# Cross-attention scores woven into the query projection, and one VectorE addition moved ahead, in a fused decoder layer

## The chip, the cores and the metric

The kernel runs on one core of a Trainium2 chip. The metric is the device time of one execution in microseconds, the median of the runs shown. The core has five engines that run their own lists of instructions in order and meet only at semaphores: TensorE (PE, with its weight loads as PEld), VectorE (DVE), ScalarE (ACT), GpSimd (POOL) and SyncE (SP), which issues the transfers.

## What is computed

The reference is one decoder layer in three stages. Stage A is an attention over features with a residual and a layer norm. Stage B, in which the change lies, is this (cut to what matters):

```python
ln_out = _ln(hidden_states, ln_w, ln_b)
q  = _ln(_fp8_linear(ln_out, wq, ...).reshape(b, s, g, hpg, d))    # 4 batches, 512 rows, 8 groups, 2 heads, 128
k  = _ln(_fp8_linear(ln_out, wk, ...)); v = _fp8_linear(ln_out, wv, ...)
core = _gqa(q, k, v)                                               # 512 keys
qx = _ln(_fp8_linear(ln_out, wqx, ...))
kx, vx = split(einsum(cond, w_kv_x)); kx = _ln(kx)
xout = _gqa(qx, kx, vx)                                            # 64 keys
out = einsum(_div_clamp_fp8(concat(core, xout), proj_smooth), wproj) * (proj_in_scale * proj_w_scale)
```

Stage C is a gated feed-forward layer with ternary weights.

## The kernel before

Stage B is a loop over 32 pairs: 8 head groups g times 4 batches b, n = 4g + b. Each pair has four steps st of 128 query rows, T = 4n + st. No planner sets the order: each engine has a hand-written `pair(g, b, first, last)` that writes its own list, and counted semaphores join them. The work is pipelined over pairs: while pair n's scores, softmax and products run, the projections of pair n + 1 are made (`proj_q`, line 540, bank P0; `proj_kv`, bank P1), one quarter in each step.

TensorE in one step: two score products (L634), then by step some of the projection for pair n + 1 (L536), the value products of the step before (`av`, L592 and L598), transposes of probabilities (L680), transposes of normalised queries (`turn_q`, L571, through bank MB), and the output projection of two steps before (`project_out`, L612, bank P0). At the end of step 0 of each pair come the cross-attention scores of the whole pair: eight products of 64 columns into bank MB (L716), between `proj_kv(n + 1, 0)`, or `kvx` in odd pairs, and `proj_q(n + 1, 0)`. In odd pairs `proj_kv(n + 1, 0)` stands between the scores and `proj_q`. Early in step 1, straight behind its own score products, TensorE transposes the cross-attention probabilities px (L647). Each f32 product is issued by TensorE as two weight loads and two matmuls, so L716 has 16 of each in a pair.

VectorE ends step 0 with the cross-attention softmax: it waits for `xs_made`, takes the maxima (L1393), subtracts them into px (L1395, which sets `xs_sub`), waits for ScalarE's exponential (L1037, `xexp_done`), sums, inverts and multiplies (L1399, L1401, L1403, which sets `px_scaled`), then makes the statistics of the next pair's first rows (`head_stats`). In every step it also takes score maxima (L1354), scales probabilities (L1219, `pr_scaled`), rounds the output terms (`round_terms`, L1225 to L1235) and adds an output row block to x1 (`accumulate`, L1239, `acc_done`, which frees P0).

ScalarE in step 0 takes, in this order, the exponential of px (waits `xs_sub`), the copy of the projected queries from P0 (`raw_kv`: waits `proj_q_made`, sets `raw_out`) and the copy of the projected keys and values from P1 (`kv_copy`: sets `kv_out`). TensorE's next `proj_kv` writes P1 again and so waits for `kv_out`.

The ternary weights of stage C are made in groups 2 to 6 in the free time of ScalarE and VectorE; VectorE's part, a clip (L1331), stands at the end of step 2 for b = 1, 2 and 3, and at the end of some steps 0.

Of the kernel before, what the change touches and what calls it, by code (L numbers as in the profile page):

```python
# [25 lines left out]
P = 128  # L26
NB = 4
S = 512
D = 512
KT = D // P  # L30
ST = S // P
NG = 8
SC = 64
# [7 lines left out]
Q, QX, K, V = range(4)  # L41
# [29 lines left out]
def build(nc, a, out):  # L71
    ctx = ExitStack()
    with ctx:
# [7 lines left out]
        OB, P0, P1, MB, S0, S1, T0, T1 = bank  # L81
# [6 lines left out]
        identf = sb(ctx, "identf", [P, P])  # L88
# [59 lines left out]
        XQ = sb(stageAB, "XQ", [P, NB, 4, KT, S], BF16)  # L148
# [255 lines left out]
        def _(pe):  # L404
# [135 lines left out]
            def proj_q(n, j):  # L540
                for i, c in enumerate((Q, QX)):
                    if n % NB == 0 and j == 0:
                        pe.wait_ge(s["wl_ready"], 6 * (n // NB) + 2 * (i + 1))
                    ins = project(P0[:, 256 * i:256 * i + 256], c, n, j)
                ins.then_inc(s["proj_q_made"], 1)

            def proj_kv(n, part):
                if 3 * n + part:
                    pe.wait_ge(s["kv_out"], 3 * n + part)
                if n % NB == 0 and part == 0:  # L550
                    pe.wait_ge(s["wl_ready"], 6 * (n // NB) + 6)
                if part == 0:
                    if n < NB:
                        pe.wait_ge(s["xq_ready"], KT * (n + 1))
                    pe.wait_ge(s["kvx_out"], n // 2 + 1)
                    if n >= 2:
                        pe.wait_ge(s["kxt_out"], (n - 1) // 2 + 1)
                for i, j in enumerate(KVPART[part]):
                    for c, lo in ((K, 0), (V, P)):
                        ins = project(P1[:, 256 * i + lo:256 * i + lo + P], c, n, j)  # L560
                ins.then_inc(s["proj_kv_made"], 1)
# [58 lines left out]
            def pair(g, b, first, last):  # L620
                n = 4 * g + b
                nxt = not (last and b == 3)
                for st in range(ST):
                    T = 4 * n + st
                    if T == 0:
                        pe.wait_ge(s["yA_added"], ST * NB)
                    if st == 0:
                        pe.wait_ge(s["kt_out"], n + 1)
                    for h in range(2):
                        if T:  # L630
                            pe.wait_ge(s["exp_done"], 2 * T + (h - 1))
                        if h == 0:
                            pe.wait_ge(s["qt_out"], 4 * n + st + 1)
                        mm(SB_[h][:], qT[:, h, st * P:(st + 1) * P], kT[:, :], start=True, stop=True).then_inc(s["scores_made"], 1)  # L634

                    if T in XTURN:
                        pe.wait_ge(s["pt_out"], 2 * T)
                        turn_xn(NB - 1, XTURN[T], T1)
                    if n == TT - 1 and st in (1, 2):
                        if st == 1:  # L640
                            pe.wait_ge(s["xs_sub"], TT)
                        turn_x(st - 1, st - 1)
                    if st == 1:
                        pe.wait_ge(s["px_scaled"], n + 1)
                        pe.wait_ge(s["pt_out"], 2 * T - 1)
                        for t in range(ST):
                            ins = nc.tensor.transpose(T0[:, t * P:(t + 1) * P], px[:, t, :, :].rearrange("p h c -> p (h c)"), identf[:])  # L647
                        ins.then_inc(s["pxt_made"], 1)

                    def next_proj():  # L650
                        if T >= 3:
                            pe.wait_ge(s["acc_done"], T - 2)
                        if st < 3:
                            proj_kv(n + 1, st)
                        pe.wait_ge(s["raw_out"], 4 * n + 4 + st)
                        proj_q(n + 1, st)

                    if nxt and st in (1, 3):
                        next_proj()
                    if T:  # L660
                        av(T - 1)
                    if nxt and st == 2:
                        next_proj()
                    if nxt and st == 3:
                        pe.wait_ge(s["qt_out"], 4 * n + 4 + 2)
                        turn_k(n + 1)
                    if st == 0 and T >= 2:
                        pe.wait_ge(s["acc_done"], T - 2)
                        pe.wait_ge(s["raw_out"], 4 * n + 4)
                        project_out(T - 2)  # L670
                    for h in range(2):
                        pe.wait_ge(s["pr_scaled"], 2 * T + h + 1)
                        if st == 1 and h == 0:
                            pe.wait_ge(s["pxt_out"], n + 1)
                        elif h == 1 and T in XTURN:
                            pe.wait_ge(s["xA_out"], 4 * (KT * (NB - 1) + XTURN[T] + 1))
                        elif T:
                            pe.wait_ge(s["pt_out"], 2 * T + (h - 1))
                        for t in range(ST):
                            ins = nc.tensor.transpose(TB_[h][:, t * P:(t + 1) * P], pr[:, h, t * P:(t + 1) * P], identf[:])  # L680
                        ins.then_inc(s["pt_made"], 1)
                        if h == 0 and st == 0:
                            pe.wait_ge(s["qt_out"], 4 * n + 3)
                            turn_q(n, 3)
                        if h == 0 and st in (1, 2) and nxt:
                            if st == 1:
                                pe.wait_ge(s["xs_sub"], n + 1)
                            else:
                                pe.wait_ge(s["qt_out"], 4 * n + 4 + 1)
                            turn_q(n + 1, st - 1)  # L690
                    if st == 2 and nxt and b % 2:
                        turn_kx(n + 1)
                    if st and T >= 2:
                        if b == 0 and st == 2:
                            pe.wait_ge(s["wp_ready"], g + 1)
                        if T >= 3:
                            pe.wait_ge(s["acc_done"], T - 2)
                        pe.wait_ge(s["raw_out"], 4 * n + 4 + (st + 1 if nxt else 0))
                        project_out(T - 2)
                    if st == 3 and nxt:  # L700
                        pe.wait_ge(s["kt_out"], n + 2)
                        turn_q(n + 1, 2)
                    if st == 0:
                        if nxt:
                            if b % 2:
                                pe.wait_ge(s["kv_out"], 3 * n + 3)
                                if b == 3:
                                    pe.wait_ge(s["wkx_loaded"], 16 * g + 32)
                                kvx((n + 1) // 2)
                            else:  # L710
                                proj_kv(n + 1, 0)
                        pe.wait_ge(s["qt_out"], 4 * n + 4)
                        pe.wait_ge(s["kxt_out"], n // 2 + 1)
                        for t in range(ST):
                            for h in range(2):
                                ins = mm(MB[:, (t * 2 + h) * SC:(t * 2 + h + 1) * SC], qT[:, 2 + h, t * P:(t + 1) * P],  # L716
                                         kxT[:, (b % 2) * SC:(b % 2 + 1) * SC], start=True, stop=True)
                        ins.then_inc(s["xs_made"], 1)
                        if nxt:
                            if b % 2:  # L720
                                proj_kv(n + 1, 0)
                            if T >= 2:
                                pe.wait_ge(s["acc_done"], T - 1)
                            pe.wait_ge(s["raw_out"], 4 * n + 4)
                            proj_q(n + 1, 0)

            for b in range(NB):
                pair(0, b, True, False)
# [373 lines left out]
        def _(dve):  # L1102
# [242 lines left out]
            def pair(g, b, first, last):  # L1345
                n = 4 * g + b
                nxt = not (last and b == 3)
                for st in range(ST):
# [14 lines left out]
                        quant_last(*ROUND[T, 1])  # L1363
                    if nxt and st in (1, 3):
                        head_stats(n + 1, st, (b + 1) % 2)
                    if T:
                        round_terms(T - 1)
                    if (T, 2) in ROUND:
# [15 lines left out]
                    if b < 3 and not last and st == 3:  # L1384
                        split_low(3 * (g + 1) + b, 0)
                    if st == 0:
                        if T >= 2:
                            accumulate(T - 2, (4 * b - 2) % 16)
                        if b and not last:
                            split_low(3 * (g + 1) + b - 1, 1)  # L1390
                        dve.wait_ge(s["xs_made"], n + 1)
# [234 lines left out]
```

## Time and profile before

| | |
|---|---|
| median of 3 runs | 1812.97 us (1812.79 to 1813.16) |
| the profiled execution, its own time | 1810.02 us |
| its span, first to last instruction | 1807.7 us |
| granted TensorE clock, mean | 0.998 |
| busy share: PE, PEld, DVE, ACT, POOL | 97%, 69%, 78%, 62%, 15% |
| stage B, first to last L716 block | 345.5 to 1586 us |

Times in rows are microseconds from the start of the span, unless marked ns. A row of a timeline gives start, length, engine, line, operation, what it writes and reads, and a count where like neighbours are merged; idle time before it and what ended that stand in brackets. Matmuls are pipelined: what a matmul costs in a stream is the distance from its start to the next start, not its length.

### The profile page before, as it was taken

Reading aid. Unit: us, or ns where it says so; the run is one execution under the profiler, and the core shown is the slowest. Engines: PE = TensorE matmul, PEld = TensorE weight load, DVE = VectorE, ACT = ScalarE, POOL = GpSimd, SP = SyncE. Lnnn points to the kernel's source line nnn. Section 1 sums busy time; section 2 is a strip of 40 time slices with the busy share of each in tenths; the row PEclk is TensorE's granted clock in tenths of the full one; section 3 lists DMA queues with packets and bytes.
Section 4 is the critical chain, followed back from the end, with each engine's and each line's share of the span. In section 5 each row is a group of like instructions: output and inputs, shape, how many; then the busy total and the mean of one; then the engine's idle time right before and its main releaser. Section 6 shows DMA issues by size and latency. Waiting matters only on the chain.

```text
span 1807.7 us, 32021 instructions
## 1 busy us (share of the span) xinstructions
PE 1746.5 (97%) x10933; PEld 1238.5 (69%) x11048; DVE 1410.3 (78%) x4581; ACT 1126.1 (62%) x2570; POOL 271.6 (15%) x429
## 2 busy tenths in 40 slices
PE   9999999888999999999999999999999999989997
PEld 4444445666887787777777787787778778755554
DVE  1243526689889887888888888888888888879996
ACT  1141415476777776677777667767767766557776
POOL 0000000211111111111111111111111112101111
PEclk9999999999999999999999999999999999999999
DMA  7000000111212120121112112111210112000000
GB/s 268 24 1 24 0 1 25 36 36 37 84 59 81 62 96 5 51 73 36 32 42 73 38 36 73 36 43 30 75 41 19 61 54 84 13 1 19 24 24 30
DMA packets 45599, 83.35 MB, mean 46 GB/s; under 512 B 3584, under 2 KB 22528, under 8 KB 45056
## 3 DMA queue, kind: packets, MB, share of 16 engines
q1 hardware_dynamic: 45440, 81.31, 13.7%
q8 instruction: 90, 1.47, 0.4%
q14 instruction: 69, 0.57, 0.1%
HBM read 69.77 MB, written 10.49 MB: 44 GB/s over the span
## 4 chain that ended last, share of the span: by engine, by line
PE 72%; DVE 11%; issue 9%; ACT 5%; POOL 2%; DMA 0%; POOLq 0%; ACTq 0%
PE bank L536 16%; PE bank L592 10%; PE bank L634 8%; PE bank L680 5%; PE bank L612 4%; PE bank L716 3%; PE bank L410 3%; PE bank L496 3%; PE bank L470 3%; PE bank L458 3%; PE bank L488 3%; PE bank L598 3%; PE bank L571 3%; PE bank L437 2%; PE bank L565 1%
## 5 line engine op out<-in xcount | busy, mean ns | idle before, releaser
L978 ACT ACTIVATE pr<-bank,nmx 128x512 f32<-128x512 f32 x256 | 174.6, 690 | 137.1 <-DVE nmx L1354 135.8
L536 PE MATMUL bank<-wqs,XQ 128*128 128x256 f16 x2048 | 245.1, 273 | 4.7 <-DVE x L1239 4.7
L592 PE MATMUL bank<-prT,KV 128*128 128x256 f32 x1024 | 243.4, 381 | 0.0
L634 PE MATMUL bank<-kT,qT 128*128 128x512 f32 x512 | 240.9, 593 | 0.9 <-issue 0.9
L536 PEld LDWEIGHTS bank<-wqs,XQ 128*128 128x128 bf16 x2048 | 197.0, 98 | 43.3 <-DVE x L1239 11.8
L592 PEld LDWEIGHTS bank<-prT,KV 128*128 128x128 f32 x1024 | 190.3, 191 | 50.4 <-issue 22.0
L1524 POOL TENSOR_TENSOR rdev<-gvar,cst 128x7 f32<-128x7 f32 x128 | 191.2, 1493 | 10.0
L1522 POOL TENSOR_TENSOR gvar<-mvB,geps 128x7 f32<-128x7 f32 x128 | 29.2, 228 | 1075.3 <-DVE mvB L1199 1068.3
L966 ACT ACTIVATE yb<-bank,rsT 128x128 bf16<-128x128 f32 x512 | 147.0, 378 | 57.0 <-PE bank L598 57.0
L1354 DVE TENSOR_REDUCE nmx<-bank 128x1 f32<-128x512 f32 x256 | 166.5, 680 | 6.2 <-PE bank L634 3.8
L680 PE MATMUL bank<-identf,pr 128*128 128x128 f32 x1024 | 151.5, 276 | 18.8 <-DVE pr L1219 18.2
L799 ACT ACTIVATE prT<-bank 128x512 f32<-128x512 f32 x256 | 154.5, 622 | 8.7 <-PE bank L680 8.6
L680 PEld LDWEIGHTS bank<-identf,pr 128*128 128x128 f32 x1024 | 118.1, 142 | 35.3 <-DVE pr L1219 33.8
L1209 DVE TENSOR_SCALAR nq<-raw,mvB,rdev 128x128 f32<-128x128 f32 x512 | 142.1, 342 | 0.0
L634 PEld LDWEIGHTS bank<-kT,qT 128*128 128x128 f32 x512 | 92.2, 190 | 71.7 <-issue 62.3
L840 ACT ACTIVATE qT<-bank,hlq 128x256 f32<-128x256 f32 x256 | 134.0, 594 | 9.1 <-PE bank L571 9.1
L799 ACT ACTIVATE raw<-bank 128x512 f32<-128x512 f32 x128 | 76.5, 598 | 100.0 <-PE bank L536 53.3
L1219 DVE TENSOR_SCALAR pr<-pr,ri 128x512 f32<-128x512 f32 x256 | 124.5, 486 | 9.1
L536 PE MATMUL bank<-whk,XQ 128*128 128x128 f16 x1024 | 124.6, 219 | 0.0
L536 PE MATMUL bank<-wlk,XQ 128*128 128x128 f16 x1024 | 124.6, 219 | 0.0
L612 PE MATMUL bank<-wp,cq 128*128 128x512 bf16 x418 | 116.0, 379 | 6.2 <-issue 1.1
L1185 DVE BATCH_NORM_STATS2 bnB<-raw 128x6 f32<-128x128 f32 x512 | 110.8, 279 | 13.3 <-ACT raw L799 13.3
(179 smaller groups left out, 3202.1 us busy)
## 6 DMA issues: line engine op xcount, KB each, us to landing
wa<-in_wgu SPq DMA_DIRECT2D x32, 512.0 KB, 3.7
wst<-in_wcat SPq DMA_DIRECT2D x21, 512.0 KB, 4.1
wpst<-in_wproj SPq DMA_DIRECT2D x8, 1024.0 KB, 6.4
wa<-in_wdn SPq DMA_DIRECT2D x16, 512.0 KB, 3.7
xT<-in_xT SPq DMA_DIRECT2D x4, 1024.0 KB, 6.9
wkx<-in_wkvx SPq DMA_DIRECT2D x8, 512.0 KB, 4.9
tern_gu<-wa SPq DMA_DIRECT2D x16, 256.0 KB, 2.0
wgu<-tern_gu SPq DMA_DIRECT2D x2, 2048.0 KB, 7.3
```

Source lines behind the costliest of these rows:

```text
L536: ins = mm(dst, XQ[:, b, c, k, j * P:(j + 1) * P], w, start=(k == 0 and m == 0), stop=(k == KT - 1 and m == 1))
L592: mm(OB[:, 0:2 * P], KV[:, n % 2, t, P:2 * P], prT[:, st % 2, t, :, :].rearrange("p h s -> p (h s)"), start=(t == 0), stop=(t == ST - 1))
L612: ins = mm(P0[:, :], cq[:, T % 2, c * P:(c + 1) * P], wp[:, c, :], start=(c == 0), stop=(c == 3))
L634: mm(SB_[h][:], qT[:, h, st * P:(st + 1) * P], kT[:, :], start=True, stop=True).then_inc(s["scores_made"], 1)
L680: ins = nc.tensor.transpose(TB_[h][:, t * P:(t + 1) * P], pr[:, h, t * P:(t + 1) * P], identf[:])
L799: return act_f(dst, src, ACT.Copy)
L840: ins = act_f(qT[:, 2 * c:2 * c + 2, j * P:(j + 1) * P], MB[:, c * 256:(c + 1) * 256].rearrange("p (h s) -> p h s", h=2), ACT.Identity, sc ...
L966: ins = act_f(yb[:, T % 2, c * P:(c + 1) * P], OB[:, c * P:(c + 1) * P], ACT.Copy, scale=rsT[:, T // 16, c:c + 1])
L978: act_f(pr[:, h, :], SB_[h][:], ACT.Exp, bias=nmx[:, st, h:h + 1], accum_out=su[:, st, h:h + 1]).then_inc(s["exp_done"], 1)
L1209: ins = v.tensor_scalar(nq[:, j % 2, h * P:(h + 1) * P], raw[:, h * P:(h + 1) * P], mvB[:, h, 0:1], rdev[:, h:h + 1], ALU.subtract, ALU.mult)
L1354: v.tensor_reduce(nmx[:, st, h:h + 1], SB_[h][:], AX.X, ALU.max, negate=True).then_inc(s["max_ready"], 1)
L1524: g.tensor_tensor(rdev[:], gvar[:], CPOW, ALU.pow).then_inc(s["stats_ready"], 1)
```

## The change

The new functions of TensorE's list:

```diff
+            def turn_px(n):
+                pe.wait_ge(s["px_scaled"], n + 1)
+                pe.wait_ge(s["pt_out"], 2 * (4 * n + 1) - 1)
+                for t in range(ST):
+                    ins = nc.tensor.transpose(T0[:, t * P:(t + 1) * P], px[:, t, :, :].rearrange("p h c -> p (h c)"), identf[:])
+                ins.then_inc(s["pxt_made"], 1)
+            def score_x(n, u):
+                t, h, half = u // 2, u % 2, n % 2
+                return mm(MB[:, u * SC:(u + 1) * SC], qT[:, 2 + h, t * P:(t + 1) * P], kxT[:, half * SC:(half + 1) * SC],
+                          start=True, stop=True)
+            def scores_x_and_proj_q(n):
+                m, mb = n + 1, (n + 1) % NB
+                for i, c in enumerate((Q, QX)):
+                    if mb == 0:
+                        pe.wait_ge(s["wl_ready"], 6 * (m // NB) + 2 * (i + 1))
+                    for k in range(KT):
+                        ins = score_x(n, KT * i + k)
+                        if i == 1 and k == KT - 1:
+                            ins.then_inc(s["xs_made"], 1)
+                        wh, wl = split_weights(m // NB, c, k)
+                        mm(P0[:, 256 * i:256 * i + 256], XQ[:, mb, c, k, 0:P], wh, start=(k == 0), stop=False)
+                        ins = mm(P0[:, 256 * i:256 * i + 256], XQ[:, mb, c, k, 0:P], wl, start=False, stop=(k == KT - 1))
+                ins.then_inc(s["proj_q_made"], 1)
```

TensorE, steps 1 to 3:

```diff
-                    if st == 1:
-                        pe.wait_ge(s["px_scaled"], n + 1)
-                        pe.wait_ge(s["pt_out"], 2 * T - 1)
...
-                        ins.then_inc(s["pxt_made"], 1)
                     def next_proj():
                         if T >= 3:
                             pe.wait_ge(s["acc_done"], T - 2)
                         if st < 3:
                             proj_kv(n + 1, st)
+                        if st == 1:
+                            turn_px(n)
                         pe.wait_ge(s["raw_out"], 4 * n + 4 + st)
                         proj_q(n + 1, st)
                     if nxt and st in (1, 3):
                         next_proj()
+                    elif st == 1:
+                        turn_px(n)
```

TensorE, end of step 0:

```diff
                         pe.wait_ge(s["kxt_out"], n // 2 + 1)
-                        for t in range(ST):
-                            for h in range(2):
-                                ins = mm(MB[:, (t * 2 + h) * SC:(t * 2 + h + 1) * SC], qT[:, 2 + h, t * P:(t + 1) * P],
-                                         kxT[:, (b % 2) * SC:(b % 2 + 1) * SC], start=True, stop=True)
-                        ins.then_inc(s["xs_made"], 1)
                         if nxt:
-                            if b % 2:
-                                proj_kv(n + 1, 0)
                             if T >= 2:
                                 pe.wait_ge(s["acc_done"], T - 1)
                             pe.wait_ge(s["raw_out"], 4 * n + 4)
-                            proj_q(n + 1, 0)
+                            scores_x_and_proj_q(n)
+                            if b % 2:
+                                proj_kv(n + 1, 0)
+                        else:
+                            for u in range(2 * ST):
+                                ins = score_x(n, u)
+                            ins.then_inc(s["xs_made"], 1)
```

VectorE:

```diff
+                    if st == 0 and T >= 2:
+                        accumulate(T - 2, (4 * b - 2) % 16)
                     if T:
                         round_terms(T - 1)
...
                     if st == 0:
-                        if T >= 2:
-                            accumulate(T - 2, (4 * b - 2) % 16)
                         if b and not last:
                             split_low(3 * (g + 1) + b - 1, 1)
```

Nothing is removed from or added to any engine's arithmetic: the products, their shapes and the transfers are the same.

TensorE at the end of step 0 in an even pair, before (L716 is a cross-attention score product, L536 on wqs a product of the query projection, L634 a self-attention score product of step 1, L647 the transposes of px):

```order
L716 MATMUL bank<-kxT,qT 128x64 [waits kxt_out,qt_out]
L716 MATMUL bank<-kxT,qT 128x64 x7
L536 MATMUL bank<-wqs,XQ 128x256 [waits raw_out,acc_done]
L536 MATMUL bank<-wqs,XQ 128x256 x15
L634 MATMUL bank<-kT,qT 128x512 [waits qt_out,exp_done]
L634 MATMUL bank<-kT,qT 128x512 [waits exp_done]
L647 MATMUL bank<-identf,px 128x128 [waits pt_out,px_scaled]
L647 MATMUL bank<-identf,px 128x128 x3
L536 MATMUL bank<-whk,XQ 128x128 [waits kv_out,acc_done]
```

The same place in the change (L556 for L716, L569 and L570 for L536 on wqs, L660 for L634), its first two of eight like groups:

```order
L556 MATMUL bank<-kxT,qT 128x64 [waits acc_done,raw_out,kxt_out,qt_out]
L569 MATMUL bank<-wqs,XQ 128x256
L570 MATMUL bank<-wqs,XQ 128x256
L556 MATMUL bank<-kxT,qT 128x64
L569 MATMUL bank<-wqs,XQ 128x256
L570 MATMUL bank<-wqs,XQ 128x256
```

Each score product now stands ahead of two projection products, the waits of the projection stand ahead of the first score product, and the last score product has fourteen projection products ahead of it. In odd pairs the sixteen `proj_kv` products that stood between the two kinds stand behind them.

TensorE in step 1 of the change, from the last product of `proj_kv(n + 1, 1)` on (L551 for L647):

```order
L536 MATMUL bank<-wlk,XQ 128x128
L551 MATMUL bank<-identf,px 128x128 [waits pt_out,px_scaled]
L551 MATMUL bank<-identf,px 128x128 x3
L536 MATMUL bank<-wqs,XQ 128x256 [waits raw_out]
L536 MATMUL bank<-wqs,XQ 128x256 x15
```

The 32 products of `proj_kv(n + 1, 1)`, whose first waits for `kv_out`, stood behind the transposes of px and have moved ahead of them.

VectorE in step 0 of the change (L1241 scales probabilities, L1261 is `accumulate`, L1247 to L1257 `round_terms`, L1415 the maxima of the cross-attention scores):

```order
L1241 TENSOR_SCALAR pr<-pr,ri 128x512 [waits dve_own]
L1261 SCALAR_TENSOR_TENSOR x<-bank,pscale,x 128x512 [waits out_made]
L1247 TENSOR_SCALAR yb<-yb 128x512 [waits ob_out]
L1249 TENSOR_SCALAR terms<-yb 128x512 [waits dve_own]
L1251 TENSOR_SCALAR terms<-terms 128x512 [waits dve_own]
L1253 TENSOR_TENSOR terms<-yb,terms 128x512 [waits dve_own]
L1257 TENSOR_TENSOR cq<-terms 128x512 [waits out_made,dve_own]
```

The addition stood behind L1257 before; everything behind it up to the wait for `xs_made` is the same work.

## Rows read from the trace of the kernel before

**Rows 1.** Windows, four pairs: length, busy of PE, PEld, DVE, ACT, POOL, granted clock.
```profile
915.46:1072.50 157.04, 154.44 (x1129) 123.90 (x1139) 139.04 (x497) 111.47 (x271) 27.48 (x32) 1.00 0.15 47
```
**Rows 2.** The chain of work that ended last, 750 to 770 us: start, us, what.
```profile
758.59 1.85 PE bank L716 x16
760.46 0.70 DVE xmx L1393
761.18 0.70 DVE px L1395
761.90 0.64 ACT px L1037
...
764.27 0.66 PE bank L647 x4
```
**Rows 3.** Timeline of TensorE, step 0 to 1 of pair 10 (even).
```profile
758.42 2.00 PE L716 MATMUL bank<-kxT,qT 128*128 128x64 f32 x16
760.25 1.91 PE L536 MATMUL bank<-wqs,XQ 128*128 128x256 f16 x16
762.00 1.88 PE L634 MATMUL bank<-kT,qT 128*128 128x512 f32 x4
...
766.55 1.91 PE L536 MATMUL bank<-wqs,XQ 128*128 128x256 f16 x16
```
**Rows 4.** Timeline of TensorE, the same place in pair 11 (odd).
```profile
798.71 1.89 PE L716 MATMUL bank<-kxT,qT 128*128 128x64 f32 x16
...
803.22 1.88 PE L634 MATMUL bank<-kT,qT 128*128 128x512 f32 x4
804.94 0.60 PE L647 MATMUL bank<-identf,px 128*128 128x128 f32 x4
...
807.16 1.91 PE L536 MATMUL bank<-wqs,XQ 128*128 128x256 f16 x16
```
**Rows 5.** TensorE: into the block of L716, its first two; durations (ns: least, median, most).
```profile
758.37 0.22 PE L536 MATMUL bank<-wlk,XQ 128*128 128x128 f16 x1
...
798.71 0.33 PE L716 MATMUL bank<-kxT,qT 128*128 128x64 f32 x2
...
L716 PE MATMUL bank<-kxT,qT x512: 219/275/323, 345.5 to 1586.2; 128*128 128x64 f32 x171
```
**Rows 6.** Timeline of ScalarE, step 0 of pair 10, then of pair 11.
```profile
762.44 0.58 ACT L799 ACTIVATE raw<-bank 128x512 f32<-128x512 f32 x1
762.92 0.38 ACT L799 ACTIVATE KV<-bank 128x256 f32<-128x256 f32 x1
...
802.09 0.63 ACT L1037 ACTIVATE px<-px 128x512 f32<-128x512 f32 x1 [2.46 <-DVE px L1395]
```
**Rows 7.** VectorE scaling probabilities in step 1, and TensorE's transposes, pairs 10 and 11.
```profile
769.04 0.49 DVE L1219 TENSOR_SCALAR pr<-pr,ri 128x512 f32<-128x512 f32 x1
...
770.47 0.60 PE L680 MATMUL bank<-identf,pr 128*128 128x128 f32 x4
...
809.74 0.49 DVE L1219 TENSOR_SCALAR pr<-pr,ri 128x512 f32<-128x512 f32 x1
...
811.08 0.60 PE L680 MATMUL bank<-identf,pr 128*128 128x128 f32 x4
```
**Rows 8.** VectorE's addition in step 3, and TensorE's projection behind it, pairs 10 and 11.
```profile
781.49 0.40 DVE L1331 TENSOR_SCALAR wa<-wa 128x1024 bf16<-128x1024 bf16 x1
781.80 0.75 DVE L1239 SCALAR_TENSOR_TENSOR x<-bank,pscale,x 128x512 f32<-128x512 f32 x1
...
783.06 1.91 PE L536 MATMUL bank<-wqs,XQ 128*128 128x256 f16 x16
...
822.40 0.74 DVE L1239 SCALAR_TENSOR_TENSOR x<-bank,pscale,x 128x512 f32<-128x512 f32 x1
...
823.78 1.91 PE L536 MATMUL bank<-wqs,XQ 128*128 128x256 f16 x16
```
**Rows 9.** Waits: engine, line, waited for, us in total, times, longest us.
```profile
PE bank L680 <- DVE pr L1219: 18.2, 15, 2.4
```

More of the change, by code:

```diff
@@ L642, in pair @@
                         turn_x(st - 1, st - 1)
-                    if st == 1:
-                        pe.wait_ge(s["px_scaled"], n + 1)
-                        pe.wait_ge(s["pt_out"], 2 * T - 1)
-                        for t in range(ST):
-                            ins = nc.tensor.transpose(T0[:, t * P:(t + 1) * P], px[:, t, :, :].rearrange("p h c -> p (h c)"), identf[:])
-                        ins.then_inc(s["pxt_made"], 1)
                     def next_proj():
@@ L713, in pair @@
                         pe.wait_ge(s["kxt_out"], n // 2 + 1)
-                        for t in range(ST):
-                            for h in range(2):
-                                ins = mm(MB[:, (t * 2 + h) * SC:(t * 2 + h + 1) * SC], qT[:, 2 + h, t * P:(t + 1) * P],
-                                         kxT[:, (b % 2) * SC:(b % 2 + 1) * SC], start=True, stop=True)
-                        ins.then_inc(s["xs_made"], 1)
                         if nxt:
-                            if b % 2:
-                                proj_kv(n + 1, 0)
                             if T >= 2:
```

## Prediction

> **What bounds the kernel.** I read the windows first. Over four pairs of stage B TensorE is busy for 154.4 of 157.0 us at the full clock, VectorE for 139.0, ScalarE for 111.5 [rows 1]. A busy TensorE is not one at its peak, so I then read the timeline for distances between starts. A projection product on wqs costs 0.109 us (16 from 760.25 to 762.00), a cross-attention score product 0.114 (16 matmuls from 758.42 to 760.25), though it has a quarter of the columns [rows 3]. Something other than its columns paces it. Two rows say what: the first L716 starts 0.05 behind a projection matmul, and the first two L716 of pair 11 start 0.33 - 0.275 = 0.055 apart [rows 5]. So a product of 64 columns takes 0.056, and the f32 load of its successor stretches that to 0.112 when it has only such a product to ride on, and to nothing when it has a wide one.
>
> Then the chain of waits. In pair 10 it runs L716, VectorE's maxima, the subtraction, ScalarE's exponential, VectorE again, and TensorE's transposes of px [rows 2]. **The last cross-attention score is already on the path**: VectorE starts 760.46 and TensorE's transposes start 764.27, behind self-attention scores that began at 762.00 and take 1.72 (803.22 to 804.94) [rows 2 to 4]. TensorE stood for 0.55 there. And VectorE, at 139 of 157 us, can catch up little once it is late.
>
> **Part 1, products interleaved: what TensorE saves.** A group is two f32 matmuls and two wide ones. I price it 0.056 (first f32, its successor's load having begun early), 0.112 (second f32, whose load still holds the next), and 2 x 0.109: 0.386, eight groups 3.09, plus about 0.05 for the restart behind the wait in even pairs. Before, block and projection took 3.58 (758.42 to 762.00) [rows 3], so an even pair saves 0.44. In pair 11 the stretch from 798.71 to 803.22 is 4.51 [rows 4] and becomes 3.09 + 0.89 for the 16 products of `proj_kv` (0.056 each, a 32nd of the 1.78 between the transposes and 766.55 [rows 3]): it saves 0.53. Taken alone, over 31 pairs that is some 15 us faster.
>
> No row shows f32 and f16 products alternating, so I bound it. At best the group costs what its columns cost, 2 x 0.056 + 2 x 0.109 = 0.330; at worst nothing rides and it stays at 2 x 0.114 + 2 x 0.109, about 0.45. I take 0.386, as both kinds of crossing it is made of stand in the rows. The page "TensorE: Matmul & The Clock Gate" of the Trainium skill (Part 3, what overlaps and what doesn't) says that a weight load overlaps matmuls in flight only when it targets another row group; all products here fill the array, so by that rule the group would stay at 0.45. The wide products speak against it: their loads cost nothing visible in 0.109 [rows 3].
>
> **Part 1, what it delays.** The last score product started one distance ahead of 760.25, at 1.72 behind the block's start; now it starts at 3.14 - 0.33 = 2.81. In pair 11 it was at 1.62 and goes to 2.76. So `xs_made` comes 1.1 us later in both kinds. VectorE was already waiting for it, so everything behind is late by 1.1: the subtraction, ScalarE's px, its copy of raw, its copy of KV that sets `kv_out`, px itself.
>
> **Part 2, transposes of px behind `proj_kv(n + 1, 1)`.** This hides px, but puts forward a product that waits for `kv_out`, which sits behind ScalarE's px. Pair 10: KV was copied by 762.92 + 0.38 = 763.30 [rows 6]; now 764.40, seen by TensorE at 764.45. TensorE is through with its scores at 758.42 + 3.14 + 1.72 = 763.28. It stands for 1.17. Then products and transposes, 2.28 in either order (764.27 to 766.55, px being ready at 765.4), bring it to 766.7 against 766.55 [rows 3]: 0.15 slower. Pair 11: ScalarE's px started at 802.09 [rows 6], now 803.23; KV is done 1.40 later (761.90 to 763.30), so TensorE goes on at 804.68, having been free at 798.71 + 3.09 + 0.89 + 1.72 = 804.41. It reaches the projection 2.22 later (804.94 to 807.16 [rows 4]), at 806.90: 0.25 faster. Queued behind the waiting product are the whole rest of step 1 and, through `proj_q`, ScalarE's next copies. **So at this point the saving is gone.**
>
> **What VectorE's delay costs after that.** Step 1: the first scaled probabilities were ready at 769.53, now about 770.65; TensorE wants them at 770.47 + 0.15 = 770.62: nothing to speak of. In pair 11, 810.23 becomes 811.40 while TensorE comes at 811.08 - 0.25 = 810.83: it stands for 0.57 and is 0.32 later than before [rows 7]. Step 3: `proj_q` waits for the addition that frees P0. It ended at 782.54 and 823.14 [rows 8]; VectorE shows no idle time between px and there that could absorb 1.1 us, save what GpSimd makes it wait whenever it comes. Now 783.67 against TensorE's 783.06 + 0.2, and 824.31 against 823.78 + 0.32. The pairs end 0.60 and 0.53 later. Later still ScalarE's output copy, which waits for TensorE, lets VectorE catch up, so each pair starts afresh. Where no ternary clip stands ahead of that addition (0.31 [rows 8]), the step 3 wait falls away and I take 0.30.
>
> **Part 3, the addition ahead of the rounding.** It costs 0.74 [rows 8] wherever it stands. It frees P0 before TensorE now asks for it, ahead of the first score; behind the rounding it would come too late for that. The rounded terms come up to 0.7 later and are used a step later. I cost it at nothing; its cover is that step, and without it at most 0.7 a pair would show.
>
> **The sum.** 15 pairs have the clip ahead (b = 1, 2, 3 of groups 2 to 6): 5 x 0.60 + 10 x 0.53 = 8.3. Thirteen ordinary ones: 3.9. Pairs 0, 1 and 30, where VectorE already holds TensorE (18.2 us in 15 waits, up to 2.4 each [rows 9]), I take at 0.8, between nothing and the whole delay: 2.4. Pair 31 is as before. Together +14.6 on the profiled 1810.0, or 1824.6; the median stands 3.0 above the profiled execution, so **1827.6**.
>
> At 0.330 a group the last score is 0.65 to 0.75 late; the same walk gives +0.15 for pairs with the clip, -0.1 for others, +0.5 for the three: 2.5 us, 1815. At 0.45 it is 1.6 late: 1.03, 0.7 and 1.3 give 28, or 1841.
>
> **Rivals.** *Faster.* The delay stays where it arises: VectorE makes it good before steps 1 and 3 ask. Then only the walk up to the projection counts; at 0.330 a group that is -0.34 in even and -0.66 in odd pairs, about -14 us: 1799. It decides at step 1 of odd pairs, where the scaled probabilities were there 0.85 ahead of TensorE (810.23 against 811.08 [rows 7]): delay and gain together must stay under that, and 0.75 + 0.66 don't. VectorE's load speaks against it, the wide products' free loads for its group price. *No change*: 0.330 with the delay, or 0.386 without it (+0.15 and -0.25, 1811 to 1815). *Slower still*: no riding at all, 1841. *The change does not do what it says*: the addition still comes late for the block. It stands straight behind the scaling, with TensorE's transposes and `proj_kv` or `kvx` ahead of the block, so I give that no chance of its own.
>
> **How the numbers follow.** A measurement of this kernel can tell about 0.2%, 3.6 us. My walk, with its spread in group price, 0.60; slower still 0.10; no change 0.18; faster 0.12. Slower by over 0.2% is 0.70. The range, 1809 to 1838, leaves out most of the faster case and the far end of the slower.
>
> **What would show it.** In the profile after: the first wide product to the next score product 0.218, a group 0.386; VectorE's maxima 1.1 us later behind the block's start; TensorE idle for 1.2 us in even pairs behind L660, released by ScalarE's KV; the wait for px gone; a wait of 0.5 for scaled probabilities in step 1 of odd pairs; waits of 0.2 to 0.4 for the addition in step 3. I am wrong if `kv_out` is there when the scores end, or if pairs grow shorter than the 39.3 us of now (157.0 / 4).

## The result, and the profile after

The change is slower. The median of four runs is 1831.66 us (1827.20 to 1832.88), against 1812.88 us (1809.48 to 1813.16) for the kernel before: a ratio of 1.0103, 95% interval 1.0082 to 1.0125. The prediction was 1827.6, with a range of 1809 to 1838. The profiled execution took 1832.88 us with a span of 1830.6.

The windows over pairs 14 to 17, from the first score product of pair 14 to that of pair 18, answer to [rows 1] (length, busy of PE, PEld, DVE, ACT, POOL, clock):

```profile
928.89:1087.95 159.06, 154.06 (x1129) 122.36 (x1139) 137.91 (x496) 110.73 (x271) 27.16 (x32) 1.00 0.15 47
```

Four pairs take 159.06 us where they took 157.04, and TensorE's idle time in them is 5.0 instead of 2.6. Every pair of the steady part shows it: over the 27 pairs 2 to 29 without pair 8, the starts of the score blocks stand 39.73 us apart on average, where it was 39.22. That is 13.9 us over these pairs.

The timeline of TensorE in pair 10, answering to [rows 3]:

```profile
769.84 0.43 PE L556 MATMUL bank<-kxT,qT 128*128 128x64 f32 x2
770.11 0.27 PE L569 MATMUL bank<-wqs,XQ 128*128 128x256 f16 x1
770.21 0.27 PE L570 MATMUL bank<-wqs,XQ 128*128 128x256 f16 x1
770.32 0.33 PE L556 MATMUL bank<-kxT,qT 128*128 128x64 f32 x2
...
770.71 0.33 PE L556 MATMUL bank<-kxT,qT 128*128 128x64 f32 x2
...
773.04 1.88 PE L660 MATMUL bank<-kT,qT 128*128 128x512 f32 x4
...
776.01 0.22 PE L536 MATMUL bank<-whk,XQ 128*128 128x128 f16 x1 [1.08 <-ACT KV L821]
...
777.79 0.61 PE L551 MATMUL bank<-identf,px 128*128 128x128 f32 x4
778.24 1.91 PE L536 MATMUL bank<-wqs,XQ 128*128 128x256 f16 x16
```

Read the starts. A group of one score and two wide products takes 0.39 (770.32 to 770.71). Block and projection take 3.20 (769.84 to 773.04) where they took 3.58. So the interleaving does what it was made for. Then the self-attention scores run, and TensorE stands 1.08 us for ScalarE's copy of KV.

The reason stands in the chain of waits of the same stretch, answering to [rows 2]:

```profile
772.82 0.18 PE bank L556 x2
773.02 0.70 DVE xmx L1415
773.75 0.70 DVE px L1417
774.48 0.64 ACT px L1059
775.14 0.70 DVE su L1421
...
776.10 0.69 DVE px L1425
776.79 0.78 DVE bnB L1207 x4
...
778.61 1.49 POOL rdev L1546
...
780.47 1.02 DVE nq L1231 x4
781.60 0.48 DVE pr L1241
```

VectorE's maxima start 3.18 behind the block's start (773.02 - 769.84) where they started 2.04 behind it (760.46 - 758.42). The chain no longer goes back to TensorE behind px, as before: it stays on VectorE through GpSimd and on to the scaled probabilities. ScalarE's copies sit behind its px, answering to [rows 6]:

```profile
774.48 0.63 ACT L1059 ACTIVATE px<-px 128x512 f32<-128x512 f32 x1 [4.21 <-DVE px L1417]
775.01 0.58 ACT L821 ACTIVATE raw<-bank 128x512 f32<-128x512 f32 x1
775.49 0.38 ACT L821 ACTIVATE KV<-bank 128x256 f32<-128x256 f32 x1
```

In the odd pair 11, whose block starts at 810.66, TensorE meets both waits, the one for KV and the one for the scaled probabilities, answering to [rows 4, 7]:

```profile
810.66 0.33 PE L556 MATMUL bank<-kxT,qT 128*128 128x64 f32 x2
...
814.65 1.94 PE L660 MATMUL bank<-kT,qT 128*128 128x512 f32 x4
816.86 0.22 PE L536 MATMUL bank<-whk,XQ 128*128 128x128 f16 x1 [0.27 <-ACT KV L821]
...
819.09 1.91 PE L536 MATMUL bank<-wqs,XQ 128*128 128x256 f16 x16
...
823.38 0.65 PE L703 MATMUL bank<-identf,pr 128*128 128x128 f32 x4 [0.21 <-DVE pr L1241]
```

And in step 3 of pair 10 the addition, answering to [rows 8], holds the projection, whose first weight load stands for it:

```profile
794.20 0.75 DVE L1261 SCALAR_TENSOR_TENSOR x<-bank,pscale,x 128x512 f32<-128x512 f32 x1
...
794.99 0.11 PEld L536 LDWEIGHTS bank<-wqs,XQ 128*128 128x128 bf16 x2 [0.87 <-DVE x L1261]
```

The span grew by 22.9 us, more than the 18.8 of the medians, because 3.75 of it lie ahead of the first score block (349.28 against 345.53), where the instruction lists are the same. In that execution the clock was at its lower level for part of the time there. The windows show 0.96 and 0.65 granted (the third number from the right):

```profile
300.00:345.50 45.50, 41.44 (x212) 24.15 (x210) 25.57 (x100) 15.50 (x38) 10.25 (x18) 0.96 0.12 37
345.50:349.30 3.80, 3.54 (x29) 3.48 (x29) 0.76 (x3) 2.02 (x4) 0.00 (x0) 0.65 0.00 0
```

The lower clock came ahead of TensorE's stand of 2.4 us in that stretch, as the self-attention scores just before it show, first in the profile before, then after:

```profile
338.92 1.96 PE L634 MATMUL bank<-kT,qT 128*128 128x512 f32 x4 [0.92 <-issue]
```

```profile
339.71 3.65 PE L660 MATMUL bank<-kT,qT 128*128 128x512 f32 x4 [0.92 <-issue]
```

Profiles of experiments below start their first block anywhere from 345.3 to 351.3, so such differences are not the change's. For that reason the experiments are also compared by the windows over pairs 14 to 17.

### The profile page after: what moved, and what is told of

It reads as the page before. It is cut to its first block, busy times and chain, and to the rows that moved or that the text cites. A ratio compares the mean times of both kernels' runs of the same rounds, so it can differ in the third digit from the quotient of the medians.

```text
span 1830.6 us, 32021 instructions
## 1 busy us (share of the span) xinstructions
PE 1749.1 (96%) x10933; PEld 1232.1 (67%) x11048; DVE 1402.4 (77%) x4581; ACT 1121.5 (61%) x2570; POOL 268.6 (15%) x429
## 4 chain that ended last, share of the span: by engine, by line
PE 62%; DVE 18%; issue 10%; ACT 5%; POOL 4%; DMA 0%; POOLq 0%; ACTq 0%
PE bank L536 9%; PE bank L618 8%; PE bank L660 6%; PE bank L703 5%; PE bank L638 4%; PE bank L410 3%; PE bank L496 3%; PE bank L470 3%; PE bank L488 3%; PE bank L458 3%; PE bank L556 3%; PE bank L597 2%; PE bank L624 2%; PE bank L437 2%; DVE nq L1231 2%
## 5 line engine op out<-in xcount | busy, mean ns | idle before, releaser
L660 PE MATMUL bank<-kT,qT 128*128 128x512 f32 x512 | 243.5, 598 | 0.9 <-issue 0.9
L536 PE MATMUL bank<-wqs,XQ 128*128 128x256 f16 x1552 | 186.5, 274 | 5.3 <-DVE x L1261 5.1
L536 PEld LDWEIGHTS bank<-wqs,XQ 128*128 128x128 bf16 x1552 | 149.1, 98 | 43.2 <-DVE x L1261 26.4
L536 PE MATMUL bank<-whk,XQ 128*128 128x128 f16 x1024 | 125.4, 220 | 21.1 <-ACT KV L821 21.1
L660 PEld LDWEIGHTS bank<-kT,qT 128*128 128x128 f32 x512 | 92.8, 192 | 72.2 <-issue 62.9
L1241 DVE TENSOR_SCALAR pr<-pr,ri 128x512 f32<-128x512 f32 x256 | 124.5, 486 | 9.1
L536 PEld LDWEIGHTS bank<-whk,XQ 128*128 128x128 bf16 x1024 | 100.2, 98 | 46.1 <-issue 43.7
L536 PE MATMUL bank<-wlk,XQ 128*128 128x128 f16 x1024 | 125.4, 220 | 0.0
```

The lines of the kernel that those rows point to most:

```text
L536: ins = mm(dst, XQ[:, b, c, k, j * P:(j + 1) * P], w, start=(k == 0 and m == 0), stop=(k == KT - 1 and m == 1))
```

## The experiments

All of them start from the changed kernel. "Four pairs" is the length of the window over pairs 14 to 17. Each ratio is to executions of the kernel before made together with that kernel; their medians lie between 1812.2 and 1814.9, so a ratio is not quite the quotient of the two medians of the table.

| kernel | median us | ratio to before (95%) | four pairs |
|---|---|---|---|
| before | 1812.88 | | 157.04 |
| the change | 1831.66 | 1.0103 (1.0082 to 1.0125) | 159.06 |
| e1_scores_apart | 1804.21 | 0.9955 (0.9942 to 0.9968) | 155.69 |
| e2_px_first | 1858.93 | 1.0245 (1.0215 to 1.0274) | 160.93 |
| e3_add_behind | 1859.05 | 1.0258 (1.0234 to 1.0283) | 162.90 |
| e4_copies_first | 1831.08 | 1.0104 (1.0082 to 1.0127) | 159.06 |
| e5_first_half | 1808.30 | 0.9979 (0.9970 to 0.9988) | 156.06 |
| e6_delay_only | 1848.89 | 1.0202 (1.0188 to 1.0216) | 161.32 |
| e7_odd_only | 1802.30 | 0.9948 (0.9935 to 0.9960) | 155.53 |
| e8_apart_add_behind | 1803.96 | 0.9962 (0.9949 to 0.9975) | 155.84 |
| e9_room_woven | 1791.64 | 0.9888 (0.9868 to 0.9909) | 154.32 |
| e10_room_apart | 1798.01 | 0.9923 (0.9906 to 0.9939) | 155.71 |

### Each part undone

**e1_scores_apart** undoes the interleaving alone:

```diff
+                        for u in range(2 * ST):
+                            ins = score_x(n, u)
+                        ins.then_inc(s["xs_made"], 1)
                         if nxt:
+                            if b % 2:
+                                proj_kv(n + 1, 0)
...
-                            scores_x_and_proj_q(n)
-                            if b % 2:
-                                proj_kv(n + 1, 0)
+                            proj_q(n + 1, 0)
```

> The change with its interleaving undone: scores in one block again, odd pairs with proj_kv between them and the projection; the transposes of px stay behind proj_kv(n + 1, 1) and the addition stays ahead of the rounding. My theory (what costs is that the last score comes 1.1 us later): kv_out comes 0.4 us before TensorE is through with its scores in even pairs, px is ready by the end of the 32 products, so the 0.55 us wait for px of even pairs goes and nothing takes its place: 15 x 0.55 = 8 us faster than the kernel before, about 1805. Rival (the new order of step 1 itself costs, since proj_kv now waits for ScalarE's copy): 1813 or more, with TensorE idle behind the self-attention scores.

Measured 1804.21, a ratio of 0.9955: faster than the kernel before. The timeline of TensorE in an even pair:

```profile
756.38 1.99 PE L556 MATMUL bank<-kxT,qT 128*128 128x64 f32 x16
758.21 1.91 PE L536 MATMUL bank<-wqs,XQ 128*128 128x256 f16 x16
759.96 1.88 PE L660 MATMUL bank<-kT,qT 128*128 128x512 f32 x4
...
763.47 0.60 PE L551 MATMUL bank<-identf,px 128*128 128x128 f32 x4
```

From 759.96 to 763.47 are 3.51 us, just the self-attention scores (1.72) and 32 products (1.79). There is no wait for KV and none for px. The new order of step 1 is a gain of 0.6 us in each even pair (pair 10 takes 39.68 from block to block, where it took 40.29). It is the interleaving that costs, and it costs more than it shows against the kernel before: 27 us.

**e2_px_first** puts the transposes of px back ahead of `proj_kv(n + 1, 1)`:

```diff
+                    if st == 1:
+                        turn_px(n)
                     def next_proj():
...
-                        if st == 1:
-                            turn_px(n)
...
-                    elif st == 1:
-                        turn_px(n)
```

> The change with the transposes of px back ahead of proj_kv(n + 1, 1). Theory (lateness of the last score): TensorE waits 2.1 us for px in even pairs and 1.1 in odd ones instead of 1.2 and 0.3 for the copy of KV; some of it is time in which it would have waited for scaled probabilities anyway: about 0.35 a pair worse than the change, 1839 to 1845. Rival (the order of step 1 is what costs): faster than the change, near 1813.

Measured 1858.93. The direction was right and the size was not: over the four pairs of the window, where the clock was full, it is 1.87 us above the change, 0.47 a pair. The rest is another effect, in the timeline of pair 18 and the window over it:

```profile
1104.87 0.66 PE L551 MATMUL bank<-identf,px 128*128 128x128 f32 x4 [1.92 <-DVE px L1424]
...
1107.98 2.28 PE L536 MATMUL bank<-wqs,XQ 128*128 128x256 f16 x12
```

```profile
1104.00:1110.00 6.00, 5.13 (x48) 4.62 (x49) 5.20 (x22) 1.93 (x5) 1.68 (x2) 0.72 0.00 0
```

TensorE stood 1.92 us for px, and behind that the granted clock fell to the lower of its two levels (1.2 instead of 2.4 GHz) for part of the stretch: a mean of 0.72 over six us. The same stand in pair 14 left the clock full, and the whole pairs, 14 and then 18, show what the lower clock costs:

```profile
943.93 0.66 PE L551 MATMUL bank<-identf,px 128*128 128x128 f32 x4 [1.92 <-DVE px L1424]
```

```profile
936.93:978.36 41.43, 38.41 (x275) 30.51 (x273) 35.65 (x127) 29.47 (x71) 6.94 (x8) 1.00 0.10 33
1097.86:1140.94 43.08, 40.06 (x275) 31.78 (x273) 35.76 (x127) 29.46 (x71) 6.87 (x8) 0.96 0.10 32
```

That is 1.6 us a pair. The stand of 1.92 us comes in 16 even pairs of this profile; the clock fell behind ten of them and stayed full behind six. Ten times 1.6 us is 16 of the 29 us by which the way from the first to the last score block is longer than in the change. The mean clock of the whole execution was 0.987.

**e3_add_behind** puts the addition back behind the rounding, the interleaving kept:

```diff
-                    if st == 0 and T >= 2:
-                        accumulate(T - 2, (4 * b - 2) % 16)
                     if T:
                         round_terms(T - 1)
...
                     if st == 0:
+                        if T >= 2:
+                            accumulate(T - 2, (4 * b - 2) % 16)
```

> The change with the addition of step 0 back behind the rounding. Now the first score waits for it: 0.7 us a pair at the block's start (VectorE ended it at 759.1 in pair 10 before, the block could start at 758.4), and all behind shifts: 20 us over the change, 1850. If the move of the addition is worth nothing: 1832.

Measured 1859.05, 27 us over the change and 0.96 a pair in the window. The waits of TensorE between 450 and 1540 us name it:

```profile
PE bank L536 <- ACT KV L821: 18.7, 27, 1.1
PE bank L556 <- DVE x L1261: 14.9, 14, 1.7
```

The first score product waits up to 1.7 us for the addition, more than the 0.7 that I read off pair 10. **e8_apart_add_behind** takes e1 and puts the addition back in the same way (the same diff):

> The kernel before with only the transposes of px moved behind proj_kv(n + 1, 1): scores apart, the addition back behind the rounding. Theory: the addition's place is worth nothing without the interleaving, since the projection asks for P0 only behind the scores: within 2 us of e1_scores_apart, 1804. If e1's gain came from the addition, 1813.

Measured 1803.96. It is the kernel before with px's transposes moved and nothing else. So the addition's place is worth next to nothing when the scores stand apart (0.15 us in four pairs, no difference in the medians), and what e1 gains comes from the place of px's transposes. The third part of the change only pays for what the first part asks.

### Lateness against saving

**e6_delay_only** places the scores in one block behind the projection. The loads ride no better than before; only the last score is late:

```diff
                     for k in range(KT):
-                        ins = score_x(n, KT * i + k)
-                        if i == 1 and k == KT - 1:
-                            ins.then_inc(s["xs_made"], 1)
...
                 ins.then_inc(s["proj_q_made"], 1)
+                for u in range(2 * ST):
+                    ins = score_x(n, u)
+                ins.then_inc(s["xs_made"], 1)
```

> The change with the scores in one block behind the query projection: no weight load is hidden better than before, and the last score comes 1.75 us later than before. This is lateness alone. My walk gives +0.8 (even) and +0.5 (odd) at the projection of step 1, +1.0 for scaled probabilities and up to +1.15 at the addition of step 3: 32 us over the kernel before, 1845. If lateness costs little and something else in the change is slow, 1810 to 1820.

Measured 1848.89, and 1.07 us a pair in the window over the kernel before. From the first to the last score block it takes 1272.2 us, where the kernel before takes 1238.9: 33.3 us more, and the walk gave 32. (Another 5.8 us of this profile lie ahead of the first block.) So lateness, 1.75 us of it, costs about what the walk gives, though e6 also has the gain of px's transposes in it: over e1, which has that gain and no lateness, it is 1.41 a pair.

**e5_first_half** keeps the interleaving but has all eight scores ahead of the first eight wide products:

```diff
                     for k in range(KT):
-                        ins = score_x(n, KT * i + k)
-                        if i == 1 and k == KT - 1:
-                            ins.then_inc(s["xs_made"], 1)
                         wh, wl = split_weights(m // NB, c, k)
+                        if i == 0:
+                            score_x(n, 2 * k)
                         mm(P0[:, 256 * i:256 * i + 256], XQ[:, mb, c, k, 0:P], wh, start=(k == 0), stop=False)
+                        if i == 0:
+                            ins = score_x(n, 2 * k + 1)
+                            if k == KT - 1:
+                                ins.then_inc(s["xs_made"], 1)
```

> The change, but the eight scores stand one by one ahead of the eight products of the projection's first half (Q), instead of one ahead of each two of both halves. The saving on TensorE is the same (0.056 + 0.112 for each score), but the last score starts 2.0 us behind the block's start in odd pairs instead of 2.76. Theory (saving against lateness): 0.35 us late instead of 1.1, of which some 0.3 a pair of the saving survives: about 1804. Rival (interleaving itself harms, wherever the last score stands): near the change's 1831.

Measured 1808.30, 0.9979: faster than before, by less than I expected. Interleaving in itself does no harm. The block and the projection take 3.21 us in pair 10, as in the change, but the last score product starts 2.11 us behind the block's start instead of 2.87. It is worth 23 us to have the last of the same eight products 0.76 us earlier. But e5 is no better than e1 with its scores apart: in even pairs TensorE still stands 0.32 us for KV, and pair 10 takes 40.09 us against e1's 39.68.

**e7_odd_only** uses e5's order in odd pairs and e1's in even ones:

```diff
+                        if b % 2 == 0 or not nxt:
+                            for u in range(2 * ST):
+                                ins = score_x(n, u)
+                            ins.then_inc(s["xs_made"], 1)
                         if nxt:
...
+                            if b % 2:
+                                scores_x_and_proj_q(n)
+                                proj_kv(n + 1, 0)
+                            else:
+                                proj_q(n + 1, 0)
```

> Scores in one block in even pairs (as in e1_scores_apart) and one ahead of each product of the first half of the projection in odd pairs (as in e5_first_half). Theory: even pairs keep their 0.6 us gain, odd pairs gain 0.2 to 0.35, since there the scores stand ahead of proj_kv as well: about 1800, 3 to 5 us under e1_scores_apart. Rival (odd pairs gain nothing, VectorE being as late as TensorE is early): 1804.

Measured 1802.30, 0.9948 (0.9935 to 0.9960), the lowest median of the kernels that compute the whole reference. Four pairs take 155.53 against e1's 155.69: odd pairs gain under 0.1 each, less than the 0.2 to 0.35 expected. That the medians of e1 and e7 differ is not shown, since their intervals overlap.

### Which wall

**e4_copies_first** has ScalarE copy raw and KV ahead of its exponential of px:

```diff
+                        if nxt:
+                            raw_kv(n + 1, 0, (b + 1) % 2)
                         act.wait_ge(s["xs_sub"], n + 1)
                         act_f(px[:, :, :, :], px[:, :, :, :], ACT.Exp).then_inc(s["xexp_done"], 1)
-                        if nxt:
-                            raw_kv(n + 1, 0, (b + 1) % 2)
```

> The change with ScalarE's copies of raw and KV ahead of its exponential of px in step 0. kv_out then no longer hangs on the last score, and TensorE's 21 us of waits for KV go. Theory (VectorE's lateness is the second wall behind the first): they come back as waits for scaled probabilities in step 1 and for the addition in step 3, 1828 to 1834. Rival (the wait for KV is the whole cost): 20 us faster than the change, near 1811.

Measured 1831.08: no difference, and four pairs take 159.06 us in both. The waits of TensorE between 450 and 1540 us, first of the change, then of e4:

```profile
PE bank L536 <- ACT KV L821: 19.0, 28, 1.1
PE bank L703 <- DVE pr L1241: 9.0, 21, 1.1
```

```profile
PE bank L703 <- DVE pr L1241: 23.3, 35, 1.1
```

The wait for KV, the largest one that the change brought, is gone, and 14.3 us of it came back at the scaled probabilities of VectorE. A wait that is taken away was not the bound if another stands right behind it.

**e9_room_woven** and **e10_room_apart** give VectorE room instead. In e4 and in e1 VectorE's sum, reciprocal and multiplication of px are left out, so the cross-attention probabilities are not normalised:

```diff
-                        own.do(v.tensor_reduce(su[:, :, 2:4], px[:, :, :, :], AX.X, ALU.add))
-                        own.sync()
-                        own.do(v.reciprocal(rix[:], su[:, :, 2:4]))
-                        own.sync()
-                        v.tensor_tensor(px[:].rearrange("p t h s -> p (t h) s"), px[:].rearrange("p t h s -> p (t h) s"),
-                                        rix[:].rearrange("p t h -> p (t h)").unsqueeze(2).to_broadcast([P, 2 * ST, SC]),
-                                        ALU.mult).then_inc(s["px_scaled"], 1)
+                        v.memset(rix[:], 1.0).then_inc(s["px_scaled"], 1)
```

> e4_copies_first (the change, ScalarE's copies ahead of its exponential of px) with VectorE's sum, reciprocal and multiplication of px left out, so that the cross-attention probabilities are not normalised: VectorE has 1.6 us more room behind the last score, and that is more than the 1.1 us by which it is late. Theory (both walls down, only TensorE's saving is left): 0.4 us a pair faster than the same with the scores apart (e10_room_apart), 12 us, about 1788. Rival (the woven products themselves or something unseen cost time): as slow as e10_room_apart or slower.

> e1_scores_apart with the same three VectorE instructions left out: the base for e9_room_woven. TensorE hardly waits for VectorE there, so the 1.6 us a pair are worth little: 1798 to 1803.

Measured 1791.64 and 1798.01: woven is 6.4 us faster than apart. The windows over pairs 14 to 17, first e9, then e10:

```profile
913.04:1067.36 154.32, 152.50 (x1129) 122.73 (x1139) 132.32 (x488) 111.72 (x271) 27.20 (x32) 1.00 0.16 48
```

```profile
912.25:1067.96 155.71, 153.88 (x1129) 123.85 (x1139) 133.43 (x488) 111.44 (x271) 27.19 (x32) 1.00 0.15 48
```

That is 0.35 a pair, near the 0.4 expected. So TensorE's saving is real, and it turns into time once VectorE has 5.6 us more room in four pairs (132.32 busy against 137.91). With the scores apart the same room is worth nothing there (155.71 against e1's 155.69). The two kernels differ in one thing more, since e9 has ScalarE's copies first and e10 has not; but between 450 and 1540 us TensorE of e10 never waits for ScalarE, so the place of the copies takes no wait off it. The medians show only half of the 12 us expected. In the profiles, pair 0 (49.5 us against 47.3) and pair 8 (44.8 against 42.6) were longer in e9, and both had the lower clock for longer (0.95 against 0.98 granted in pair 0, 0.92 against 0.96 in pair 8). Why is open.

## Why the prediction held, and where a term missed

- **The group at 0.386 us**: 0.39 measured, so both bounds, 0.330 and 0.45, are out. The page "TensorE: Matmul & The Clock Gate" of the Trainium skill (Part 3, what overlaps and what doesn't) says that a weight load overlaps matmuls in flight only when its row group differs. The trace does not agree: with the group at 0.45, as the prediction worked it out by that rule, block and projection would still take 3.6 us, and they take 3.2.
- **The last score 1.1 us late**: VectorE's maxima start 1.14 us later behind the block's start in pair 10.
- **The wait for KV**: 1.17 forecast in even pairs. The row shows 1.08 of idle time; by starts it is 1.25 (773.04 + 1.72 = 774.76 to 776.01). So the projection of step 1 comes 8.40 behind the block's start in pair 10 (778.24 - 769.84), where it was 8.13 (766.55 - 758.42): 0.27 later, not 0.15. In odd pairs I forecast a wait of 0.27 and the projection 0.25 earlier than before. It comes at 819.09 - 810.66 = 8.43, where it was 807.16 - 798.71 = 8.45: only 0.02 earlier. This term was mis-sized, for two reasons. I let TensorE go on 0.05 behind the end of ScalarE's copy; the rows show 0.14 (775.49 + 0.38 to 776.01). And in pair 11 the copy of KV ends 1.53 behind the start of ScalarE's px (815.19 to 816.72), where I took the 1.40 of pair 10.
- **Scaled probabilities in step 1**: +0.32 forecast for pair 11, and 12.72 against 12.37 behind the block's start, +0.35. TensorE was to wait 0.57 for them and waited 0.38 by starts: it came later than forecast, and VectorE came when it was forecast. So the mis-sized term ahead of it cost nothing in the sum of odd pairs, which is luck. In pair 10 no wait was forecast, and none is shown.
- **The addition in step 3**: pair 10 was to stand 0.60 later from there on, pair 11 0.53. The distance between blocks grew from 40.29 to 40.82 (+0.53) and from 38.84 to 39.36 (+0.52).
- **The sum**: the 15 pairs with the clip were forecast at 8.3 us and grew by 8.5. The 13 without it were taken at 0.30 each, 3.9 together, and grew by 7.7, so this term was too small. The even ones grew by 0.30 to 0.32, as forecast, but for pairs 4 (0.52) and 8. The odd pairs 3, 5 and 7 grew by 0.54, although nothing waits for the addition there: their scaled probabilities come 0.48 later behind the block's start in step 1 (12.71 against 12.23 in pair 5). Pair 29 grew by 1.06. The three unusual pairs (0, 1 and 30) were forecast at 2.4 together and grew by 1.7, 0.3 and 1.0. All together this is 19.2 us where 14.6 was forecast, and the medians grew by 18.8. Pair 8 grew by 2.3: TensorE stood longer there for VectorE's normalisation, and the granted clock over the pair was 0.96, where it was 1.00 before. The stand in the profile before, then after:

```profile
708.31 0.63 PE L577 MATMUL bank<-identf,kn 128*128 128x128 f32 x4 [3.20 <-DVE nq L1209]
```

```profile
718.41 0.82 PE L603 MATMUL bank<-identf,kn 128*128 128x128 f32 x4 [4.48 <-DVE nq L1231]
```

- **The addition ahead of the rounding costs nothing**: right as a cost (e1 against e8). I also wrote that it would be needed, and e3 shows that its old place costs 27 us with the interleaving.
- **The rivals**: "faster" asked that VectorE absorb the delay, and e4 and e6 say that it can't. "The change does not do what it says" is out, by the start of the block.

What the prediction did not see is that the two halves of the change pull apart: I walked them together and never asked for the second alone. The walk of pair 10 holds the answer: without the delay no wait for KV arises and the 0.55 us for px goes, 8 us in all. The ratios of e1 and e8 then show 8 and 7 us.

## What to carry to other kernels

When small products are spread under a long stream to hide their weight loads, count what the last of them releases. Here 0.4 us a pair was saved on the busiest engine, and the result of the small products came 1.1 us later on a chain through two engines, one of which had little idle time. Here it was better to put all the small products into the first half of the stream (e5), and at least as good to leave them apart (e1). And test the parts of a change one by one: here one part was worth some -8 us and another +27.

## What was unexpected of the hardware

- A stand of TensorE of 1.92 us was followed by a stretch at 1.2 GHz in ten of 16 pairs (e2, clock 0.72 over six us in pair 18), and the same stand left the full clock in the other six, while the stands of 1.1 us of the change kept the full clock in the window over pairs 14 to 17. A wait can so cost more than its length: the ten pairs lost another 1.6 us each. What decides between the ten and the six is not shown.
- The same instructions of stage A ended up to 6 us apart in different executions (first score block at 345.3 to 351.3 us). In the profile after, this goes with the lower clock in that stretch. It had fallen before TensorE's stand of 2.4 us for VectorE, in scores that took 3.65 us instead of 1.96; the profile before has the same stands, of 0.92 us ahead of these scores and of 2.4 us behind them, at the full clock. What decides between them stays open.
